# Finer steps in the attention stage of a cross-attention and fp4 feed-forward block

### What is the reference?

```python
# x (2, 2048, 512), ctx (2, 77, 512), 16 heads of 32, float32
n = layernorm(x)
q, k, v = heads(n @ w_q.T + b_q), heads(ctx @ w_k.T + b_k), heads(ctx @ w_v.T + b_v)
x = x + concat(softmax(q @ k.T / sqrt(32)) @ v) @ w_o.T + b_o
def fp4(t):                                   # blocks of 16 of the last axis
    s = maximum(max(abs(t)) / 6, 1e-12)       # per block
    return nearest_of_0_half_1_1p5_2_3_4_6(abs(t / s)) * sign(t) * s
y = layernorm(x)                              # w_gate, w_up (1408, 512), w_down (512, 1408)
h = silu(fp4(y) @ fp4(w_gate).T) * (fp4(y) @ fp4(w_up).T)
out = x + fp4(h) @ fp4(w_down).T
```

### What was edited?

Units 0 and 1 of the weights are loaded ahead of the context and the key weights, units 2 and 3 ahead of the query weights, and the value weights after these. The query product is made for one tile of tokens at a time, all four groups of heads into one bank, and copied out by VectorE instead of ScalarE. Scores, their maxima and the exponentials go bank by bank (6, 6 and 4 heads), each bank with its own waits; a bank of scores waits for the exponentials of the same bank of the tile before, and the turning of probabilities for the banks it reads. The maxima are three reductions a tile instead of two. The order of calls is new on all engines, in the feed-forward stages too, and the slots of the three half-precision buffers with it; the same work is done on the same units. Of the order lists only the loads and the head of TensorE's are shown.

```diff
 GW = HG * CTX
...
-
-SCORE_PARTS = []
-for g in range(GROUPS):
-    own = range(g * HG, (g + 1) * HG)
-    SCORE_PARTS.append([(b, min(part), len(part)) for b in range(SBANKS)
-                        if (part := [h for h in own if h // PER_BANK == b])])
+def bank_heads(bank):
+    return range(bank * PER_BANK, min((bank + 1) * PER_BANK, HEADS))
+
+
+
+SCORE_PARTS = [[(g, min(part), len(part)) for g in range(GROUPS)
+                if (part := [h for h in bank_heads(bank) if h // HG == g])] for bank in range(SBANKS)]
+
+
+FILL_BANKS = {(half, f): sorted({(half * HALF * CTX + col) // CTX // PER_BANK
+                                 for at, w in FILLS[f] for col in (at, at + w - 1)})
+              for half in range(2) for f in range(2)}
 
 ROUND_K = 2.0 ** 23 / 12.0
...
-    "exps": (0, 1, 2, 3),
...
+    "exps": ((0, 2), (1, 2), (0, 1), (0, 0), (1, 1), (1, 0), (2, 0), (2, 2), (2, 1), (3, 0), (3, 2), (3, 1)),
...
+    "scores": ((0, 2), (1, 2), (0, 1), (0, 0), (2, 2), (1, 1), (1, 0), (2, 1), (2, 0), (3, 0), (3, 1), (3, 2)),
+    "scores_max": ((0, 2), (1, 2), (0, 1), (0, 0), (1, 1), (1, 0), (2, 2), (2, 1), (2, 0), (3, 0), (3, 1), (3, 2)),
...
+            load_u(0)
+            load_x(1)
+            load_u(1)
             load_ctx()
-            load_x(1)
             load_x(0)
             load_wk()
-            load_u(0)
+            load_u(2)
+            load_u(3)
+            load_bo()
+            load_wq()
+            load_bv()
+            load_u(4)
+            load_u(9)
             load_wv()
-            load_bv()
             load_u(8)
+            load_u(10)
             load_u(5)
-            load_wq()
-            load_u(10)
-            load_u(1)
-            load_u(2)
-            load_u(4)
-            load_u(3)
-            load_u(9)
-            load_bo()
             load_u(6)
             load_u(7)
             w_turn(0)
...
-            def queries(g):
+            def queries(e):
+
                 pe.wait_ge(ld_wq, 16)
-                for e in range(TILES):
-                    wait_copied(pe, ("x", e))
-                next_bank(("q", g))
-                for c in range(KC):
-                    last = nc.tensor.matmul(bank_of(("q", g))[:, :], wq[:, c, g * P:(g + 1) * P], xT[:, c, :],
-                                            start=(c == 0), stop=(c == KC - 1))
+                wait_copied(pe, ("x", e))
+                next_bank(("q", e))
+                for g in range(GROUPS):
+                    for c in range(KC):
+                        last = nc.tensor.matmul(bank_of(("q", e))[:, g * P:(g + 1) * P], wq[:, c, g * P:(g + 1) * P],
+                                                xT[:, c, e * P:(e + 1) * P], start=(c == 0), stop=(c == KC - 1))
                 last.then_inc(turned, 1)
...
-                pe.wait_ge(k_copied, HG)
+                pe.wait_ge(k_copied, KEY_STEPS)
...
-            def scores(e):
+            def scores(e, bank):
                 if e == 0:
-                    for g in range(GROUPS):
-                        wait_copied(pe, ("q", g))
-                    pe.wait_ge(spread_copied, len(CHUNKS))
+                    pe.wait_ge(k_copied, KEY_STEPS)
+                    if bank < 2:
+                        pe.wait_ge(spread_copied, (3, len(CHUNKS))[bank])
                 else:
-                    pe.wait_ge(exp_done, e)
-                for g in range(GROUPS):
-                    for bank, first, heads in SCORE_PARTS[g]:
-                        at = (first % PER_BANK) * CTX
-                        own = (first - g * HG) * CTX
-                        last = nc.tensor.matmul(sc[:, bank, at:at + heads * CTX], qT[:, g, e * P:(e + 1) * P],
-                                                kbd[:, g, own:own + heads * CTX], start=True, stop=True)
+                    pe.wait_ge(exp_done, nth("exps", e - 1, bank))
+                wait_copied(pe, ("q", e))
+                for g, first, heads in SCORE_PARTS[bank]:
+                    at, own = (first % PER_BANK) * CTX, (first - g * HG) * CTX
+                    last = nc.tensor.matmul(sc[:, bank, at:at + heads * CTX], qT[:, g, e * P:(e + 1) * P],
+                                            kbd[:, g, own:own + heads * CTX], start=True, stop=True)
                 last.then_inc(s_done, 1)
 
             def turn_probs(e, half, f):
-                pe.wait_ge(exp_done, nth("exps", e))
+                for bank in FILL_BANKS[half, f]:
+                    pe.wait_ge(exp_done, nth("exps", e, bank))
...
-                    pe.wait_ge(exp_done, TILES)
+                    if t < SBANKS:
+                        pe.wait_ge(exp_done, nth("exps", TILES - 1, t))
...
             warm()
+            turn_x(2)
+            turn_x(3)
             product_k()
-            turn_x(3)
+            turn_largest(0)
             turn_x(0)
+            turn_x(1)
+            spread_largest(0)
+            queries(0)
+            queries(3)
+            scores(0, 2)
             product_v()
-            turn_x(1)
-            turn_x(2)
+            queries(1)
+            turn_probs(0, 1, 1)
             spread_v()
-            queries(0)
-            queries(1)
+            scores(1, 2)
             queries(2)
-            queries(3)
-            turn_largest(0)
-            spread_largest(0)
-            scores(0)
+            scores(0, 1)
             turn_largest(1)
+            scores(0, 0)
             spread_largest(1)
-            turn_probs(0, 1, 1)
-            scores(1)
-            turn_probs(0, 1, 0)
+            scores(2, 2)
+            scores(1, 1)
+            scores(1, 0)
...
-            def copy_queries(g):
-                act.wait_ge(bq_ready, 1)
-                wait_turned(act, ("q", g))
-                nc.scalar.activation(qT[:, g, :], bank_of(("q", g))[:, :], ACT.Identity, bias=bq_scaled[:, g:g + 1],
-                                     scale=float(DH) ** -0.5).then_inc(free[FILL["q", g][0]], 1)
...
-            def exps(e):
+            def exps(e, bank):
                 if e >= 2:
-                    wait_turned(act, max((("p", e - 2, half, f) for half in range(2) for f in range(2)),
-                                         key=lambda name: FILL[name][2]))
-                act.wait_ge(smax_done, 2 * e + 2)
-                for h in range(HEADS):
+                    for name in [("p", e - 2, half, f) for (half, f), banks in FILL_BANKS.items() if bank in banks]:
+                        wait_turned(act, name)
+                act.wait_ge(smax_done, nth("scores_max", e, bank))
+                for h in bank_heads(bank):
                     at = (h % PER_BANK) * CTX
-                    last = nc.scalar.activation(probs[:, e % 2, h * CTX:(h + 1) * CTX], sc[:, h // PER_BANK, at:at + CTX],
+                    last = nc.scalar.activation(probs[:, e % 2, h * CTX:(h + 1) * CTX], sc[:, bank, at:at + CTX],
...
-            def scores_max(e):
-
-                dve.wait_ge(s_done, e + 1)
-                full = PER_BANK * (SBANKS - 1)
-                nc.vector.tensor_reduce(smax[:, e % 2, 0:full].rearrange("p (b h) -> p b h", h=PER_BANK),
-                                        sc[:, 0:SBANKS - 1, 0:PER_BANK * CTX].rearrange("p b (h s) -> p b h s", s=CTX),
-                                        AX.X, ALU.max, negate=True).then_inc(smax_done, 1)
-                nc.vector.tensor_reduce(smax[:, e % 2, full:HEADS],
-                                        sc[:, SBANKS - 1, 0:(HEADS - full) * CTX].rearrange("p (h s) -> p h s", s=CTX),
+            def copy_queries(e):
+                dve.wait_ge(bq_ready, 1)
+                wait_turned(dve, ("q", e))
+                nc.vector.scalar_tensor_tensor(qT[:, :, e * P:(e + 1) * P],
+                                               bank_of(("q", e))[:, :].rearrange("p (g t) -> p g t", g=GROUPS),
+                                               float(DH) ** -0.5, bq_scaled[:, :].unsqueeze(2).to_broadcast([P, GROUPS, P]),
+                                               ALU.mult, ALU.add).then_inc(free[FILL["q", e][0]], 1)
+
+            def scores_max(e, bank):
+
+                heads = bank_heads(bank)
+                dve.wait_ge(s_done, nth("scores", e, bank))
+                nc.vector.tensor_reduce(smax[:, e % 2, heads[0]:heads[-1] + 1],
+                                        sc[:, bank, 0:len(heads) * CTX].rearrange("p (h s) -> p h s", s=CTX),
```

More of the change, by code:

```diff
@@ L113 @@
          for i, (name, slot) in enumerate(SILU_ORDER)}
-LAST_QUERIES = max((("q", g) for g in range(GROUPS)), key=lambda name: FILL[name][2])
+LAST_QUERIES = max((("q", e) for e in range(TILES)), key=lambda name: FILL[name][2])
 SEQUENCE = {
[L119 to L122, removed]
-    "exps": (0, 1, 2, 3),
-    "h_bound": (0, 4, 1, 2, 3, 5),
-    "h_factors": (0, 1, 4, 2, 3, 5),
+    "add_bias": (3, 1, 2, 0),
+    "add_residual": (2, 1, 3, 0),
+    "down": ((0, 1), (0, 0), (0, 2), (0, 3), (4, 1), (4, 3), (1, 3), (4, 0), (4, 2), (1, 1), (1, 2), (1, 0),
```

(392 more changed lines are left out.)

341 lines of the change are left out of this document (123 added, 218 removed), and 46 rows, old and new, of tables (FILL_ORDER, HALF_ORDER, SILU_ORDER, SQUARE_ORDER).

### What did one profiled run look like?

One profiled execution on the slowest core, in us unless ns is written; L12 is line 12 of the kernel. 1 busy time (PEld: TensorE's weight loads), 2 busy tenths in 40 slices (PEclk: granted clock), 3 DMA queues, 4 the chain that ended last, 5 costly groups with the idle time before them and its releaser, 6 DMA issues.

```text
span 209.1 us, 2610 instructions; the slowest of 8 cores (203.6 to 209.1 us)
## 1 busy us (share of the span) xinstructions
PE 181.7 (87%) x777; PEld 104.2 (50%) x777; DVE 146.1 (70%) x222; ACT 122.2 (58%) x284; POOL 141.9 (68%) x98
## 2 busy tenths in 40 slices
PE   6329999994595998929899999999999999999991
PEld 6329574432374867619443544355444544444440
DVE  0433589948878889778888999868977988452022
ACT  2022532759999598969485578665955775641000
POOL 1333007968878997849999486999997699845000
PEclk9955799888666799995598889999888998889998
DMA  5999998100007980896455882226659255555214
GB/s 118 290 330 365 331 341 194 52 0 3 0 6 134 290 176 2 187 200 116 94 110 151 200 235 67 53 52 129 121 40 208 56 100 94 110 100 100 50 39 163
DMA packets 54581, 28.27 MB, mean 135 GB/s; under 512 B 50779, under 2 KB 50907, under 8 KB 54056
## 3 DMA queue, kind: packets, MB, share of 16 engines
q1 hardware_dynamic: 54280, 28.11, 56.8%
q10 hardware_dynamic: 288, 0.00, 0.1%
HBM read 14.48 MB, written 1.05 MB: 74 GB/s over the span
## 4 chain that ended last, share of the span: by engine, by line
PE 63%; DMA 11%; ACT 9%; POOL 6%; issue 5%; DVE 3%; SPq 1%; ACTq 0%; DVEq 0%; POOLq 0%
PE tp L892 23%; PE sc L906 11%; PE tp L812 7%; DMA dnT<-in_wkT 6%; PE tp L879 4%; PE tp L906 4%; POOL half L472 4%; PE sc L802 3%; ACT probs L1062 3%; DMA gu<-half 3%; POOL w_raw L280 3%; PE tp L774 3%; DMA xT<-half 2%; PE tp L864 2%; PE sc L848 2%
## 5 line engine op out<-in xcount | busy, mean ns | idle before, releaser
L892 PE MATMUL tp<-gu,xT 128*128 128x512 f16 (+1 forms) x288 | 63.0, 384 | 0.3 <-DMA xT<-half 0.3
L472 POOL TENSOR_TENSOR half<-w_raw,half 128x1024 f16<-128x1024 f32 (+1 forms) x23 | 47.1, 2051 | 13.2 <-ACT half L468 13.2
L257 POOL TENSOR_TENSOR w_raw<-w_raw,w_rec 128x1024 f32<-128x1024 f32 (+1 forms) x17 | 31.8, 1883 | 24.5 <-DVE w_rec L252 24.4
L892 PEld LDWEIGHTS tp<-gu,xT 128*128 128x128 f16 x288 | 29.3, 102 | 33.5 <-issue 17.0
L268 DVE SCALAR_TENSOR_TENSOR w_raw<-sq,w_raw 128x1024 f32<-128x1024 f32 (+1 forms) x23 | 26.8, 1167 | 6.7 <-ACT sq L263 6.6
L468 ACT ACTIVATE half<-w_raw 128x1024 f16<-128x1024 f32 (+1 forms) x23 | 23.6, 1024 | 10.1 <-POOL w_raw L280 5.5
L263 ACT ACTIVATE sq<-w_raw 128x1024 f32<-128x1024 f32 (+1 forms) x23 | 23.1, 1002 | 7.3 <-DVE w_raw L274 4.8
L906 PE MATMUL sc<-dnT,gu 128*128 128x512 f16 x99 | 24.3, 403 | 0.0
L280 POOL TENSOR_TENSOR w_raw<-w_raw,w_amax 128x1024 f32<-128x1024 f32 (+1 forms) x12 | 22.3, 1860 | 0.4 <-DVE w_raw L274 0.3
L227 DVE TENSOR_REDUCE w_amax<-w_raw 128x64 f32<-128x1024 f32 (+1 forms) x17 | 19.5, 1170 | 3.9 <-DMA w_raw<-in_ffn_w 3.9
L274 DVE SCALAR_TENSOR_TENSOR w_raw<-sq,w_raw 128x1024 f32<-128x1024 f32 (+1 forms) x16 | 18.3, 1143 | 0.3
(11 more groups left out here) (110 smaller groups left out, 267.6 us busy)
## 6 DMA issues: line engine op xcount, KB each, us to landing
w_raw<-in_ffn_w SPq DMA_DIRECT2D x16, 512.0 KB, 15.7
x_res<-in_x SPq DMA_DIRECT2D x2, 512.0 KB, 6.9
dnT<-in_wkT SPq DMA_DIRECT2D x1, 1024.0 KB, 11.9
dnT<-in_wvT SPq DMA_DIRECT2D x1, 1024.0 KB, 14.6
gu<-in_wqT SPq DMA_DIRECT2D x1, 1024.0 KB, 16.1
wo<-in_woT SPq DMA_DIRECT2D x1, 1024.0 KB, 7.6
out<-x_res SPq DMA_DIRECT2D x4, 256.0 KB, 2.3
gu<-half SPq DMA_TRANSPOSE x17, 4.5
```

The lines of the kernel that those rows point to most:

```text
L257: nc.gpsimd.tensor_tensor(blocks(u.values[n]), blocks(u.values[n]), per_block(u.rec[n]), ALU.mult) \
L472: engine.tensor_tensor(halves_of(kind, n, 1), whole_of(kind, n), halves_of(kind, n, 0), ALU.subtract) \
L892: last = nc.tensor.matmul(bank_of(name)[:, 0:width], yT[:, a, c, t * P:(t + 1) * P], gu[:, units_[0]:units_[-1] + 1, :, w, c * P:(c + 1) * P],
```

### How fast was the old version?

| | us |
|---|---|
| time, median of 3 (lowest to highest) | 211.37 (209.05 to 212.1) |
| time of the profiled execution | 210.94 |
| its span, slowest core (fastest core) | 209.1 (203.6) |
| TensorE busy | 181.7 |
| VectorE busy | 146.1 |
| GpSimd busy | 141.9 |
| ScalarE busy | 122.2 |
| weight loads of TensorE busy | 104.2 |
| granted clock, mean over the cores' dies | 0.852 and 0.869 |

### Faster or slower?

The edit saved 6.6% of the run time.

The changed kernel takes 195.97 us (195.72 to 197.73) where the kernel before took 211.35 us beside it (209.05 to 212.1): a ratio of 0.934, 95% interval 0.921 to 0.947. The span of the profiled execution is 193.8 us, 15.3 us less. Measured again later, the same pair took 192 and 204.4 us, ratio 0.942 (0.937 to 0.948).

What follows compares the result with a forecast made beforehand. Bounds: TensorE's f16 products behind the first gate product, unchanged, and the stretch ahead of it, with late exponentials and GpSimd's weight quantization. A start 10 us earlier less 2 us takes 8 us off 211.4: 203 us, 196 to 211 for 8 times in 10.

Steps and rivals of the forecast that it cites:

- a start 10 us earlier, less 2 us for smaller pieces and the later key weights: Ahead of the first gate product: the closing sum, 8 us off 211.4, giving 203 us.
- the earlier start of GpSimd: Weight quantization at the kernel's start: weights of 1.9 us per product enter GpSimd some 6 to 10 us earlier.
- early weights count by themselves: Ahead of the gate products: GpSimd has 70 us to do either way, so an earlier start was counted as time off.
- The cost of queries by tile: Query product on TensorE: matmuls go from 32 to 128 at quarter width, 14.7 us, or 28 us at clock 0.50.
- The first exponentials: Attention: third-bank scores wait for one tile's queries only, so exponentials begin near 35 us instead of 51.85.
- The stretch behind the first gate product: From 110.28 to 204.2 us: waits almost only for TensorE's f16 products, 94 us, their number unchanged.
- The rival, small f32 matmuls at the low clock: Before the first gate product: they add 13 us to TensorE, eating the gain; 216 us; slower by over 2% 0.10.

### Why was the prediction right in direction and short in size?

The prediction was 203 us, 196 to 211, with 0.70 for faster by over 2%. The changed kernel took 195.97 us against 211.35: the right side, at the lower edge of the range (0.03 us below it), with a gain of 15.4 us where 8 were forecast.

**What made the kernel faster.** The stretch ahead of the first gate product is shorter by 14.9 us of the 15.3 us that the span lost (95.2 us for 110.1). VectorE does 78 to 80 us of work there in both kernels, and its idle time fell from 32.1 to 15.7 us. The whole change does it: weights that arrive first, attention in pieces small enough to be slipped between them, and orders on all engines written for both. No part of it that was tried did it alone. With the first units of the weights loaded behind the query weights the changed kernel took 206.3 us (ratio 1.012 to the kernel before), with scores handed on by whole tiles 218 to 221 us (1.082 for the one with an interval). In the kernel before, the finer hand-over alone gave 203.5 us (0.997), early units alone 209.5 us (1.019), both in the old orders 206.5 us (1.007); the whole change beside them 192 us (0.942). The three kernels with a part undone have orders edited by hand, and in the first of them the weights come even later than before the change, so their losses may be larger than what the part is worth; the three additions to the kernel before show that neither idea, nor both, paid in the old orders. That the new orders make the difference is what is left by this, and not shown alone: queries made by tile and copied out by VectorE stand in every kernel with the new orders and in none with the old ones, so the two are not separated.

**Where the time went.** Only 6.3 of the 14.9 us are there when the exponentials end (81.3 us for 87.6). The rest lies between the last exponential and the first gate product, 13.9 us for 22.5. There TensorE has the same last products to do in both kernels, and took 14.6 us for them before, at a mean clock of 0.66, and 10.4 us after, at 1.00. So some 4 us of the gain go with a TensorE that is no longer slowed behind waits, and the rest with shorter waits.

**The step that was mis-sized** is the last of the sum, "a start 10 us earlier, less 2 us for smaller pieces and the later key weights". The first gate product came 14.9 us earlier. The estimate took the earlier start of GpSimd (6 to 10 us; measured 5.8, from 18.3 to 12.5 us), carried it through, and entered the smaller pieces as a cost. The gain is more than that head start; it is also the idle time closed behind it: by 40 us GpSimd has done 21.9 us of work for 13.6, VectorE 29.7 for 21.6.

**The reason that was wrong** is that early weights count by themselves. Put early in the old orders (two units ahead of the key weights, one ahead of the value weights) they gave GpSimd its start at 13.8 us, and then it did 4.41 us of work between 20 and 40 us, less than the 7.22 before. The key weights landed behind them, the series of keys, values, spread and queries moved from 30.25 to 35.26 us at its last step, and VectorE waited 3.2 and 3.1 us on that series with weights behind it. The Trainium skill, "TensorE: Matmul & The Clock Gate", section "Architectural detail: the array is 16× 32×32, not 1× 128×128", has VectorE's and ScalarE's queues as strictly first in, first out. The traces agree for VectorE: with scores by whole tiles it stood still for 8.22 us for one value product, with a reciprocal of weights next but one in its order, which ran behind it without a wait.

**The cost of queries by tile was right in size.** Forecast were 14.7 to 28 us for four times as many matmuls of a quarter of the width; they took 17.5 us for 15.24, the last 32 of them 120 ns each at a granted clock of 0.93. The first exponentials came at 40.8 us, not near 35 as forecast: two tiles of queries go before the first scores (9.37 us), and the key product starts at 17.23 us, 3.1 us later than before, behind the earlier units.

**The stretch behind the first gate product was right.** It was said to stay at 94 us and is 93.1. That its chain of waits was almost only f16 products was not quite so: in the kernel before it leaves TensorE from 121.3 to 135.8 us for the quantization on the other engines, though TensorE itself is busy for 94.1 of the 94.4 us. And after the change it is made otherwise: matmuls in flight for 89.6 us instead of 94.1, since the granted clock is 0.97 instead of 0.91, and waits for the rest. Measured again, with the clock at 1.00, it took 92.0 us, where the kernel before with only the finer hand-over needed 89.4 (108.1 to 197.5 us), at 1.00 too. Some 2.6 us of the gain are given back there, it seems in waits for turned halves: the first trace of the changed kernel has TensorE wait 3.3 us for such transfers behind its first gate product, where before it waited 0.3.

**The rival, small f32 matmuls at the low clock, did not decide.** The clock is 0.67 over the first 30 us (0.77 before), then 1.00 from 60 to 95 us. And a higher clock without the new orders brought little: the kernel before with idle TensorE filled by matmuls of the identity had a mean clock of 0.91 in that stretch instead of the 0.80 of the first profile, and took 203.5 us in one execution against 204.5. TensorE was done sooner and then waited 2.1 us for ScalarE. Its last output product still ran slowly (5.40 us for 3.60), so what a full clock all the way would bring stays open.

### What carries over to other kernels?

Where engines run fixed orders and two streams of work share them, ask of every stretch which engine has the same work in both versions and how long it idles: here that one difference (32.1 to 15.7 us on VectorE) is as large as the gain. In these kernels work brought in early was kept only where nothing that waits stood ahead of it in an order, so an earlier load, a finer hand-over and new orders are to be tried together; the first two, each alone and both together in the old orders, measured between nothing and a loss. A load moved ahead delays another: look at what TensorE's first long series waits for before the order of loads is touched.

### What did the runs show of the hardware?

The same kernel before took 211.35 us in the first measurement, with granted clocks of 0.84 to 0.87 in its cores, and 204.4 to 205.0 us beside the experiments, on three chips, with 0.89 to 0.92. That is 3%, half of what the change brings, so only ratios of kernels run side by side were compared. Filling TensorE's waits raised the mean clock by some 0.04 and moved the time by about 1 us, in one execution.
